# First block of a two-part transformer kernel: three places for the value rows on their way through DRAM, and a table load moved to other steps

## The edit

The value rows get a third place, in the first two thirds of `early`, for batch 2; only batch 3 waits, for the first store. The first writing of `prT` waits until three stores have landed. `use_gelu`, the load by hand of the table with Gelu, runs four steps behind the first (in steps 4 to 11, in which there is a Gelu) where it ran one step behind (steps 1 to 8).

```diff
+        vw_third = early[0:M, 0:2, :].rearrange("p a (h d) -> p (a h) d", d=D)
+        def value_rows(b):
+            return vw_third if b == 2 else vw_rows[:, b % 3, :, :]
...
-                sp.dma_start(vw_flat[b].rearrange("(h m) d -> m h d", m=M), vw_rows[:, b % 2, :, :]).then_inc(vw_flat_out, 16)
+                sp.dma_start(vw_flat[b].rearrange("(h m) d -> m h d", m=M), value_rows(b)).then_inc(vw_flat_out, 16)
...
-                    if b >= 2:
-                        act.wait_ge(vw_flat_out, 16 * (b - 1))
-                    dst, src = vw_rows[:, b % 2, h0:h0 + 7:2, :], bank[0:M, :].rearrange("p (h n) -> p h n", h=4)
+                    if b == 3:
+                        act.wait_ge(vw_flat_out, 16)
+                    dst, src = value_rows(b)[:, h0:h0 + 7:2, :], bank[0:M, :].rearrange("p (h n) -> p h n", h=4)
...
                 later(act, c_made, n - 1)
+                if n == 0 and g == 0:
+                    act.wait_ge(vw_flat_out, 48)
...
-                run(1, use_gelu)
+                run(4, use_gelu)
```

## The program it belongs to

```python
x = x + xattn(_layernorm(x), ctx_1024, mask, Wq, Wk, Wv, Wo, bo)   # softmax over 77 rows, 16 heads
x = x + ffn(_layernorm(x), W1, b1, W2, b2)                          # bitlinear, gelu, bitlinear
x = x + xattn_plain(_layernorm(x), ctx_1024, ctx_1024)
x = x + local_layers(_layernorm(x), ...)                            # six layers
```

## Where the time went without the edit

| | before |
|---|---|
| median of 3 runs | 1945.67 us (1940.86 to 1946.1) |
| profiled execution: own time, span | 1947.56 us, 1945.7 us |
| busy PE, DVE, ACT, POOL | 1814.2, 1403.5, 1574.8, 1526.5 us |
| granted TensorE clock, mean | 0.962 |
| granted clock, 44 to 52, 52 to 78, 78 to 84, 84 to 128 us | 0.94, 0.50, 0.97, 1.00 |
| value rows taken out | 44.1 to 60.4 us |
| table loads of ScalarE between 40 and 112 us | 11 of 1.28 us |

### Profiler output for the unedited kernel

One profiled execution on the slowest core, in us unless ns is written; L12 is line 12 of the kernel. 1 busy time (PEld: TensorE's weight loads), 2 busy tenths in 40 slices (PEclk: granted clock), 3 DMA queues, 4 the chain that ended last, 5 costly groups with the idle time before them and its releaser, 6 DMA issues. The chain is left out here.

```text
span 1945.7 us, 78119 instructions
## 1 busy us (share of the span) xinstructions
PE 1814.2 (93%) x31832; PEld 1276.3 (66%) x31832; DVE 1403.5 (72%) x3018; ACT 1574.8 (81%) x3117; POOL 1526.5 (78%) x795
## 2 busy tenths in 40 slices
PE   7899646899999999999999999999999999999996
PEld 5566423567667776767676777767776767666765
DVE  3489543678777777777777778777777777777754
ACT  5467656998888888898888888888888888988873
POOL 2289849788888888888888888889888888878840
PEclk8799767999999999999999999999999999999998
DMA  3600000001011301012110122010121010110111
GB/s 94 183 1 1 1 22 19 25 23 44 25 44 32 88 25 44 22 41 81 32 34 25 44 62 58 25 44 22 44 79 44 22 44 25 53 35 25 44 35 33
DMA packets 50211, 79.90 MB, mean 41 GB/s; under 512 B 13211, under 2 KB 35533, under 8 KB 49101
## 3 DMA queue, kind: packets, MB, share of 16 engines
q1 hardware_dynamic: 49181, 73.95, 13.8%
q10 hardware_dynamic: 528, 1.05, 0.2%
q0 software_dynamic: 160, 0.00, 0.0%
HBM read 23.48 MB, written 3.57 MB: 14 GB/s over the span
## 5 line engine op out<-in xcount | busy, mean ns | idle before, releaser
L1220 POOL TENSOR_TENSOR rot<-raw,tab 128x1024 f32<-128x1024 f32 x192 | 453.0, 2359 | 211.8 <-DVE raw L1301 158.1
L1638 PE MATMUL ps_l<-wqkv,xT 128*128 128x512 f32 x1152 | 582.6, 609 | 14.5 <-ACT raw L1475 6.4
L1222 POOL TENSOR_TENSOR raw<-raw,tab 128x1024 f32<-128x1024 f32 x192 | 453.6, 2362 | 15.1
L1272 DVE TENSOR_REDUCE ps_l<-sq 128x8 f32<-128x512 f32 x384 | 263.4, 691 | 111.0 <-ACT sq L1469 110.6
L1469 ACT ACTIVATE sq<-ps_l 128x512 f32<-128x512 f32 x384 | 231.4, 602 | 47.2 <-PE ps_l L1638 43.9
L1638 PEld LDWEIGHTS ps_l<-wqkv,xT 128*128 128x128 f32 x1152 | 192.7, 194 | 108.1 <-issue 53.0
L1646 PE MATMUL ps_l<-ident,rot 128*128 128x128 f32 x1536 | 240.3, 280 | 21.5 <-POOL rot L1228 14.3
L1646 PEld LDWEIGHTS ps_l<-ident,rot 128*128 128x128 f32 x1536 | 178.2, 142 | 97.9 <-issue 63.3
L1301 DVE TENSOR_TENSOR raw<-raw,ps_l 128x1024 f32<-128x1024 f32 x192 | 229.6, 1217 | 5.4
L1227 POOL TENSOR_TENSOR rot<-rot,raw 128x1024 f32<-128x1024 f32 x96 | 226.6, 2360 | 7.5
L1475 ACT ACTIVATE raw<-ps_l 128x512 f32<-128x512 f32 x384 | 226.3, 603 | 6.2 <-POOL rot L1228 6.2
(11 more groups left out here) (228 smaller groups left out, 3514.6 us busy)
## 6 DMA issues: line engine op xcount, KB each, us to landing
vs<-v_l SPq DMA_DIRECT2D x48, 390.0 KB, 4.0
vs<-v_l SPq DMA_DIRECT2D x120, 130.0 KB, 3.3
vs<-v_l SPq DMA_DIRECT2D x48, 260.0 KB, 4.1
wqkv<-in_wqkv SPq DMA_DIRECT2D x6, 1536.0 KB, 7.8
lwo<-in_lwo SPq DMA_DIRECT2D x48, 64.0 KB
vw_flat<-vw_rows SPq DMA_DIRECT2D x4, 616.0 KB
vw<-vw_flat SPq DMA_DIRECT2D x4, 576.0 KB, 4.2
lw<-in_w SPq DMA_DIRECT2D x6, 341.0 KB
```

The costliest lines, as they stand in the source:

```text
L1220: pool.tensor_tensor(w, r, tab[:, u, 2 * k, t:t + 1, :].broadcast_to([P, HEADS, DH]), ALU.mult).then_inc(rot_step, 1)
L1222: pool.tensor_tensor(r, r, tab[:, u, 2 * k + 1, t:t + 1, :].broadcast_to([P, HEADS, DH]), ALU.mult).then_inc(rot_step, 1)
L1272: dve.tensor_reduce(n2[:, t, 8 * j:8 * j + 8], sq[:, i % NSQ, :].rearrange("p (h d) -> p h d", d=DH), X_AXIS, ALU.add).then_inc(n2_done, 1)
L1638: pe.matmul(ring("project", t, j), xT[:, b, c0:c0 + P], w, start=True, stop=True).then_inc(proj_made if j < 4 else values_projected[t], 1)
```

## A guess before measuring

It took no engine as full, ScalarE's program order holding the first tiles: 6.5 (first take) + 2.6 + 3 + 1.5 + 1 (table loads) = 14.6 us, less about 1 for other waits, giving 1932 us, between 1926 and 1939.

## Timing with the edit

About level: a run takes 0.19% less time than it did.

| | before | after |
|---|---|---|
| median of 12 runs each | 1945.77 us (1940.86 to 1948.57) | 1942.07 us (1940.38 to 1943.28) |
| ratio of the times | | 0.9981, 95% interval 0.9972 to 0.9989 |
| profiled execution: own time, span | 1947.56 us, 1945.7 us | 1942.99 us, 1941.2 us |
| busy PE, DVE, ACT, POOL | 1814.2, 1403.5, 1574.8, 1526.5 us | 1806.6, 1404.0, 1558.1, 1525.6 us |
| granted TensorE clock, mean | 0.962 | 0.965 |

The kernel is 3.7 us faster (0.19%, 2.1 to 5.4 us by the interval) where 13.7 us were forecast.

The account below looks back on a forecast made before the run.

Parts of the forecast that it names:

- That wait: First take of probabilities: it now waits for the third store of value rows, landed at 65.28 us; take 2.5 us earlier.
- no engine is full: Claim for the whole stretch that the change touches: no engine is full there; no size of its own.
- The first take: First take of probabilities, at 67.83 us before: to come about 5 us earlier, 6.5 with the scores done ahead.
- The other half: Step 1: without its pair of table loads (2 x 1.28 us) the whole chain of stores moves 2.5 us forward.
- Table loads of steps 2 to 4: ScalarE's removed table loads in steps 2, 3 and 4: claimed worth 8.1 us together.
- The loads of steps 3 and 4: ScalarE's table loads there: 2.6 us for step 3's Ln and Exp, 3 for the pair around, 1.5 for step 4's.
- VectorE's wait of 3.05 us: Step 3: VectorE waits for ScalarE's result, so the Ln and Exp loads lie on the path outright: 2.6 us.
- another pair of loads: Step 3: the pair around the Ln and Exp loads, in a stretch where ScalarE is full: 3 us.
- step 2's pair: Step 2: ScalarE's pair of table loads goes, claimed worth 1 us.
- The scores done ahead of the take: Before the first take: TensorE does a block of scores that now follows it, at the low clock: 1.5 us.
- the way to the other side: TensorE, idle before the third store lands, keeps the 0.50 clock some 20 us longer: whole gain lost, 1948 us; no separate chance.
- The later steps: Steps behind the changed stretch: they keep their pace, so the gain arrives at the end: 1932 us.

## Review

### Why the prediction was wrong: size, not direction

Two causes keep the gain at 3.7 us, where 13.7 us were forecast. The table loads taken away stood for the most part in stretches that another engine limits: in steps 3 and 4 six loads (7.7 us) brought 2.7 us, since TensorE was busy all of 84 to 96 us. And the third place for value rows moved the first take of probabilities, from which all later steps follow, by only 2.3 us, since it now waits for the third store of value rows, which lands when it always did (65.49 and 65.28 us). That wait was foreseen; the worth of the table loads (8.1 us for those of steps 2 to 4, on the ground that no engine is full there) was the step that failed. What the wait costs is shown by the run in which the third rows have a place of their own and the take waits for no store: it took 0.9929 of the time before, 13.8 us less, where the change as made took 3.7 us less. TensorE's pause and the low clock behind it went with the wait.

The forecast's terms one by one:

- The first take was to come about 5 us earlier: half right. That the stores follow one another on one queue and set the earliest take was foreseen (2.5 us), and it is what happened: from the first value rows to the take it is 21.58 us, where a second profiled execution of the kernel before has 23.91, 2.3 us more. The other half, that the first store would start 2.5 us earlier once step 1's pair of table loads is gone, failed: the loads stood for the most part in a wait. Without them ScalarE waits 2.06 us for VectorE's shifted scores, and the way from the first exponential of step 1 to the first value rows fell from 4.96 to 4.42 us: 0.5 us in place of 2.5.
- Table loads of steps 2 to 4 were to bring 8.1 us: this is the term that missed most. The loads of steps 3 and 4, priced at 7.1 us, brought 2.7 us: from the take that opens step 3 to the first Gelu it is 24.92 or 24.93 us in all three executions with the loads and 22.19 or 22.20 us in all five without. The four loads of step 3 (5.1 us) brought 0.6 us of it. The forecast read VectorE's wait of 3.05 us for ScalarE's result as a place on the path, priced another pair of loads by a stretch in which ScalarE is full, and overlooked that TensorE was busy 12.00 of 12.00 us between 84 and 96 us: that no engine is full was the false sentence. ScalarE's freed time became a longer wait for TensorE, 3.06 instead of 1.63 us. Of step 2's pair, priced at 1 us, the second load brought nothing (7.12 and 7.11 us from the take before it to step 3); what the first was worth cannot be told apart from the clock.
- The scores done ahead of the take were to bring 1.5 us: they are done ahead, at full clock. But TensorE then stands still for 7.9 us and works at the 0.50 clock (1.2 GHz of 2.4) up to 72 us. With six multiplications put into the pause, the clock stayed at 1.00 in the profiled execution and the way from the take to the first Gelu fell from 38.51 to 35.66 us, 2.85 us; the time went from 0.9981 to 0.9963 of before. The pause's clock was named as the way to the other side, with a price of the whole gain; it exists and costs about 3 us.
- The profile that the forecast started from had a long low clock, the longest of the eight executions profiled. In a second profiled execution of the same kernel the low stretch lasted 10 us instead of 27, and the first Gelu started at 107.26 instead of 112.07 us. Set beside that one, the kernel after gains 0.53 us from the first exponential of step 1 to the first value rows and 2.33 us from there to the take, loses 1.86 us from the take to step 3 (16.32 instead of 14.46 us; the low clock now falls there), and gains 2.73 us from there to the first Gelu: 3.7 us, as in the medians of twelve. That the third figure is the clock is argued from the run with the pause filled, where that way took 13.47 us; the agreement to a tenth may be luck, as the parts behind the block differ by more from one execution to the next.
- The later steps were to keep their pace, so that the gain arrives at the end: this fits, but is not shown exactly. Six table loads (7.7 us) put in behind the first Gelus raised the time by 6.4 us (some 3.6 to 9.3 us by the intervals), a low stretch of the clock that followed them included. From the end of the block on every kernel profiled took 1683 to 1687 us, in no order that goes with the lead it had; that spread is as large as the gain.

The parts cannot be told apart well by their times: with the third place alone the kernel took 1.2 us less (interval from 3.5 us less to 1.2 us more), with the table loads alone 3.5 us less, with both 3.7 us less. In the profiled execution with the third place alone a lead of 4.0 us at the first Gelu was gone 12 us later, in a second low stretch of the clock. The second execution of the kernel before shows one at the same place; the kernels without the old loads show none there, except the one with six loads put in behind the first Gelus, where TensorE stood still for 4.19 us and worked at 0.50 from 116 to 126 us. That the old loads bring on that stretch, by leaving TensorE short of work, fits this (it is busy 11.87 of 14 us between 96 and 110 us with the third place alone, and 13.66 with both parts). Against it stands the first execution of the kernel before, which has the same loads and kept the full clock there, so the cause stays open. Open too is how often the kernel before falls into the long low stretch: two profiles showed it once.

### What to carry to other kernels

A third buffer that takes away a wait is only worth what the next wait in the same chain allows: before borrowing its space from another buffer, look up when the last transfer out of it lands, and which instruction needs the space back. Time freed on an engine is priced by who is full in that stretch, not by one neighbour's wait: read the busy time of every engine in the window, and take a long "12.00 of 12.00" seriously. And where a stretch of low clock lies in the profile, profile the unchanged kernel a second time before subtracting two profiles; here that alone moved the first Gelu by 4.8 us. Measure distances inside each execution, too: these reached the same instruction, ahead of every edit, up to 2.2 us apart.

### What the runs showed of the hardware

- The same instructions in the same order had TensorE at 0.50 from 51 to 78 us in one execution and from 58 to 68 us in another. A pair of score multiplications took 1.40 us in there and 0.79 us outside. The Trainium skill, page "TensorE: Matmul & The Clock Gate", part 1 on the clock gate, says that the half rate is the default, that activity releases it, and that the same kernel shows a different number of slow multiplications from run to run; on the last point this case's traces agree, with 27.3 and 10.2 us at the low clock.
- A pause of 7.9 us of TensorE was followed by the 0.50 clock, one of 4.19 us behind the put-in loads too, one of 3.07 us behind filler work was not. The length of the pause alone does not decide: in the kernel before, the clock fell at 51 us, in a pause of 2.05 us, in one execution, and in the other it was still at 1.00 behind the same pause and fell at 58 us, in a longer one.
- A table load takes 1.28 us of ScalarE here and nothing behind it: the load that starts at 95.13 us before ends where the next copy starts, at 96.42 us.

```profile
95.13 1.28 ACT L670 ACT_TABLE_LOAD   x1
96.42 1.57 ACT L651 ACTIVATE early<-ps_f 128x512 f32<-128x512 f32 x3
98.02 1.28 ACT L641 ACT_TABLE_LOAD   x1
```

  The Trainium skill, page "ScalarE: Activation LUTs", section "What ACT_TABLE_LOAD costs", puts a switch at 1283 ns and a drain of about 1380 ns, 2.66 us together. The 1283 ns agree, the drain does not show in these rows, and the measurement decides.
- A logarithm and an exponential behind each other took two loads of 1.28 us where the loads were placed automatically (lines 658 and 660 before), and none where the set that has both had been loaded by hand and no other had come in between (lines 665 and 667 after).
